# An audio tower on one core: GpSimd's input differences and VectorE's combine are put at other places in the step

### What does this kernel compute?

```python
# x (16, 375, 256); three taps at delays 0, 3, 6 -> 369 frames of 256
h = concat(x[:, 0:369], x[:, 3:372], x[:, 6:375]) @ W.T + b
z = layernorm(h)
gate, u = split(z @ Wi.T)                      # 2 x 384
u = causal_conv(u, conv_w, taps=4) + conv_b
forget, inp = split(u @ Wg.T + bg)
alpha = exp(-8 * softplus(forget_base) * sigmoid(forget))
xt = sqrt(1 - alpha**2 + 1e-6) * sigmoid(inp) * u
s = scan(s = alpha * s + xt)                   # along the 369 frames
h = h + (gelu(gate) * s) @ Wo.T
h = h + gelu(layernorm(h) @ bw1.T + b1) @ bw2.T + b2   # bw: binarized weights
```

### What does the change do?

The differences of sequence `i + 2` are formed in step `i` itself, behind a new wait for `xt_ready`, which VectorE raises when the scaled input of sequence `i` is done and the scans begin; before, they were formed one step earlier, behind the low part of another sequence. On VectorE the combine of the same sequence moves from ahead of the input term to behind `gated`, ahead of `y_low`. In step 1 the two were in these places already, apart from the wait.

```diff
@@ def x_differences(n, p):
                 pool.wait_ge(in_x[p], 8 * (n - p) + 16)
                 pool.wait_ge(x_split, n)
+                pool.wait_ge(xt_ready, n - 1)
                 x = x_raw[:, p]
@@ GpSimd, body(i, p):
                 if at(i, 0):
                     split_x(2, p)
-                if at(i, 1):
-                    x_differences(3, 1)
                 if not at(i, 0) and exists(i + 2):
+                    x_differences(i + 2, p)
                     terms_low(i + 2)
-                if not at(i, 0) and exists(i + 3):
-                    x_differences(i + 3, 1 - p)
                 if not at(i, 0):
                     residual(i, p)
@@ VectorE, body(i, p):
                 if not at(i, 1):
-                    if exists(i + 2):
-                        x_combine(i + 2, p)
                     input_term(i)
                 scale_input(i, 0, 2)
                 scale_input(i, 2, 3)
@@
                 recur(i, range(1, KH))
                 gated(i, p)
-                if at(i, 1):
-                    x_combine(3, 1)
+                if exists(i + 2):
+                    x_combine(i + 2, p)
                 y_low(i)
```

### What does the profiler show before the change?

The page is one execution under the profiler, slowest core; times in us unless marked ns, Lnnn a source line. Parts: engine busy times, 40 slices in busy tenths (PEclk is TensorE's granted clock), DMA queues, the critical chain, the costliest instruction groups (busy, mean ns, idle before and its releaser), DMA issues.

```text
span 641.0 us, 10539 instructions
## 1 busy us (share of the span) xinstructions
PE 599.2 (93%) x3976; PEld 575.4 (90%) x3976; DVE 545.3 (85%) x1184; ACT 438.8 (68%) x646; POOL 215.3 (34%) x213
## 2 busy tenths in 40 slices
PE   9998698999999999999999999999999999999895
PEld 8897697989999899999989999999989999999785
DVE  5875889889899988889889888989988898988764
ACT  5687674866858596685859578585958768685842
POOL 4313434316061432507043350704334070410230
PEclk9999889999999999999999999999999999999988
DMA  8300000101001010100101010010101000000001
GB/s 321 121 1 25 0 1 1 48 2 30 21 1 48 1 49 2 34 15 2 48 2 49 1 36 13 3 48 1 49 0 42 8 6 20 1 24 1 25 1 47
DMA packets 5918, 18.38 MB, mean 29 GB/s; under 512 B 582, under 2 KB 951, under 8 KB 5484
## 3 DMA queue, kind: packets, MB, share of 16 engines
q1 hardware_dynamic: 5580, 17.43, 8.3%
q10 hardware_dynamic: 288, 0.28, 0.1%
HBM read 11.67 MB, written 6.05 MB: 28 GB/s over the span
## 4 chain that ended last, share of the span: by engine, by line
DVE 37%; issue 20%; POOL 18%; ACT 16%; PE 7%; DMA 1%; ACTq 0%; DVEq 0%; POOLq 0%; SPq 0%
PE ps L1188 7%; POOL v_l L390 6%; ACT g_h L648 5%; DVE state L975 4%; POOL rstd L404 4%; ACT uc L570 4%; DVE xn L909 3%; DVE state L968 3%; DVE state L981 3%; DVE stats L829 3%; DVE state L955 2%; ACT v_h L528 2%; DVE xa_l L915 2%; DVE sums L1014 2%; DVE xb_l L961 2%
## 5 line engine op out<-in xcount | busy, mean ns | idle before, releaser
L390 POOL TENSOR_TENSOR v_l<-v,v_h 128x1230 fp32r<-128x1230 f32 x13 | 38.0, 2924 | 221.4 <-ACT v_h L528 221.4
L1188 PE MATMUL ps<-u_h,wg_h 128*128 128x370 f32 x288 | 101.1, 351 | 7.3 <-DVE u_l L950 5.7
L1188 PE MATMUL ps<-u_l,wg_h 128*128 128x370 f32 x288 | 95.6, 332 | 0.0
L1188 PE MATMUL ps<-u_h,wg_l 128*128 128x370 f32 x288 | 95.4, 331 | 0.0
L1188 PE MATMUL ps<-xb_h,w_sign 128*128 128x370 f32 x256 | 88.2, 345 | 2.9 <-DVE xb_l L961 2.8
L1188 PE MATMUL ps<-w_sign,g_l 128*123 128x256 f32 x384 | 89.3, 281 | 0.0
L1188 PE MATMUL ps<-w_sign,g_h 128*123 128x256 f32 x384 | 89.2, 281 | 0.0
L1188 PE MATMUL ps<-xb_l,w_sign 128*128 128x370 f32 x256 | 86.5, 338 | 0.0
L930 DVE SCALAR_TENSOR_TENSOR uc<-ps,par,uc 128x368 f32<-128x368 f32 (+2 forms) x144 | 77.0, 593 | 2.0 <-ACT uc L570 1.6
L404 POOL TENSOR_TENSOR rstd<-var_eps,mhalf 123x3 f32<-123x3 f32 (+2 forms) x46 | 35.9, 780 | 124.3 <-DVE var_eps L901 124.3
L639 ACT ACTIVATE g<-ps,par,alpha 128x369 f32<-128x369 f32 x128 | 75.2, 695 | 2.4 <-PE ps L1188 2.4
(11 more groups left out here) (174 smaller groups left out, 1649.7 us busy)
## 6 DMA issues: line engine op xcount, KB each, us to landing
x_raw<-xT SPq DMA_DIRECT2D x16, 375.0 KB, 8.9
out<-sums SPq DMA_DIRECT2D x15, 369.0 KB
g<-wgT SPq DMA_DIRECT2D x1, 1152.0 KB, 10.6
sums<-w1T SPq DMA_DIRECT2D x1, 1024.0 KB, 6.2
g<-w2T SPq DMA_DIRECT2D x1, 1024.0 KB, 5.1
sums<-wtokT SPq DMA_DIRECT2D x2, 384.0 KB, 6.4
uc<-wiT SPq DMA_DIRECT2D x1, 768.0 KB, 8.5
beta<-woT SPq DMA_DIRECT2D x1, 384.0 KB, 7.8
```

Of the source, the lines that this page charges most:

```text
L390: pool.tensor_tensor(v_l[:, :, :, :].rearrange("p j k t -> p (j k t)"), v[:, :, :, :].rearrange("p j k t -> p (j k t)"), raw(v_h[:, :, :, ...
L1188: ins = pe.matmul(acc, a, b, start=(first and k == 0), stop=(last and k == len(pairs) - 1))
```

### How fast was the old version?

| what | before |
|---|---|
| median time | 640.26 us |
| the profiled execution | 642.84 us, span 641.0 us |
| granted clock, mean | 0.984 |
| TensorE busy | 599.2 us (93%) |
| VectorE busy | 545.3 us (85%) |
| ScalarE busy | 438.8 us (68%) |
| GpSimd busy | 215.3 us (34%) |

### Did it help?

Faster: a run takes 1.3% less time than it did.

The kernel after takes 632.19 us, the median of 4 runs (630.83 to 632.43), beside 640.37 us for the kernel before (4 runs, 640.24 to 640.54): a ratio of 0.9868, 95% interval 0.9851 to 0.9885. It is 8.2 us faster. The profiled execution took 632.34 us, with a span of 630.5 us and a mean granted clock of 0.987. The profiled execution before had a span of 641.0 us at 0.984, so these two are 10.5 us apart, more than the medians.

What follows compares the result with a forecast made beforehand. It took the step as a ring of TensorE and VectorE, about 37 us long, held at `u_l` and `xa_l`. 1.0 + 0.55 - 0.4 = about 1.2 us a step over 12 steps made 14 us: 626 us, range 617 to 637.

Steps and rivals of the forecast that it cites:

- a saving of 1.0 us a step at `u_l`: Low part of `u`, VectorE: without GpSimd's differences beside it, three chunks save 1.5 us; TensorE stops waiting, gaining about 1.0 us.
- a saving of 0.55 us at the combine: VectorE before the scans: the combine no longer delays the input term, 0.55 us; behind the gated state it costs nothing.
- a charge of 0.4 us at the scans: Scans and perhaps the start of gating: GpSimd's differences, 3 to 4 us, now beside them, allowed 0.4 us a step.
- The way and the range: Whole kernel: faster by over 0.2% with chance 0.82, and a time within 617 to 637 us.
- TensorE's weight loads waited 16.8 us in all for `u_l`: TensorE before the forget gates: the profile's wait for `u_l`, cited for the gain of about 1.0 us a step.
- Its 1.00 us for each difference beside `u_l`: GpSimd beside `u_l`: differences take 1.00 us each, read as both engines slowing each other when both read two SBUF operands.
- it should leave room on the ports: Pair of scans on VectorE: at 1.74 us, about 2.4 ns an element, it should leave GpSimd room; 0.4 us a step allowed.
- The way to the other side: Scans and gating slowed as `u_l` is, delaying the output projection: 0.5 us a step lost, 646 us; chance slower 0.13.
- the 3.1 us feared: Scans and gating in the slower case: differences add 2.6 us for the three scans and 0.5 us for gating.

### Why was the prediction right in kind and too large in size?

The prediction said 626 us, within 617 to 637, from a saving of 1.0 us a step at `u_l`, a saving of 0.55 us at the combine and a charge of 0.4 us at the scans, over 12 steps. The change was measured at 632.19 us against 640.37, 8.2 us faster instead of 14. The way and the range held, but not for the reasons given the most weight: the differences' move, 0.6 of the 1.15 us a step in the sum, brought about 0.1 us, and the combine's move nearly all.

The main cause of the gain is the combine's move off VectorE's way to the scans. With that move alone, the differences left where they were, the kernel took 633.57 us against 640.10: 6.5 of the 8.2 us. The mechanism was as forecast: with the combine ahead of it the input term started 0.6 us after the last input gate had been written, and behind the gating it fits into the time in which VectorE would wait for ScalarE's copy. VectorE now waits for the last gate (0.7 us), the hole of 1.49 us ahead of `y_low` closes without `y_low` coming later, `xa_l` comes earlier, and TensorE's waits for it between 140 and 540 us fall from 7.9 to 0.5 us. The mean step shrinks from 37.00 to 36.46 us: the 0.55 us forecast measured 0.54.

That taking the differences away from `u_l` would help was also right, and was sized too low: 1.0 us a step. `u_l` fell from a mean of 911 to 535 ns, and with the differences cut to two columns at their old place the kernel took 622.90 us, 17.2 us less, or about 1.4 us in each of the 12 steps with an overlap. The prediction's own figure had this size: TensorE's weight loads waited 16.8 us in all for `u_l`, 1.4 us a step, and with the short differences no steady step has such a wait. Its 1.00 us for each difference beside `u_l` was one row's; the five of that step take 0.62 to 1.01 us.

The step that failed is the charge of 0.4 us for putting the differences beside the scans, "it should leave room on the ports". It measured 1.2 us: the kernel after took 632.19 us, and 617.48 us with its differences cut to two columns, 14.7 us over 12 steps. The reasoning took a scan's slow pace of 2.4 ns an element as a sign that it leaves GpSimd room. The trace shows otherwise: the pair of scans takes 2.46 us beside the differences and 1.73 without them, the gating 1.55 us and 1.31, and the differences themselves are stretched from 4.1 to 6.1 us, so that the combine also waits 0.51 us for the last of them. `y_low` comes late, and TensorE waits 1.35 us a step ahead of the output projection, where it had not waited in the steady steps before. The slow pace gave no room: even a difference cut to 128x4 was listed with 0.79 us beside a scan of 0.93 us and ended with it, where the next one took 0.20 us.

This is what the Trainium skill says on the page "SBUF — State Buffer", section "SBUF: two separate sides": the pair of ports that VectorE and GpSimd share is an exclusive lock held for the whole instruction, and two SBUF inputs on VectorE contend with a GpSimd operation that reads SBUF. The trace agrees: a difference that starts beside a scan is listed with 1.24 to 1.34 us, about the scan's 0.9 us and a part of its own, beside 0.62 us for one that meets no such operation.

So the two halves of the differences' move nearly cancel: 1.4 us a step taken back at `u_l`, 1.2 us a step paid at the scans. The net worth is 1.4 us in all between the kernel with the combine alone moved and the kernel after (633.57 and 632.19 us), which their intervals don't tell from zero, where the sum had 0.6 us a step, 7 us. That missing amount is nearly all of the 6 us between forecast and result. The terms as measured don't add up exactly, for they aren't independent: with short differences at either place the second arrangement is 5.4 us faster, and with whole differences beside `u_l` the combine's move gave 6.5 us.

The way to the other side, that scans and gating would be slowed as `u_l` was and cost more than was saved, was half true: the slowing came, 0.7 us for the pair of scans and 0.24 us for the gating instead of the 3.1 us feared. With the combine's wait of 0.51 us that is about the 1.5 us that VectorE saved on `u_l`, and not more. Nor did the place among the operations with two SBUF operands matter: with the differences started as early as GpSimd was free, beside the input term and its scaling, the kernel took 631.80 us, the scaling 2.2 instead of 1.38 us, and TensorE's wait stood at `xa_l` (14.5 us in 11 steps) instead of at `y_low` (14.8 us). What did matter is the hole that the combine fills: put behind `y_low` instead, it left VectorE idle for 1.46 us again and the kernel took 635.67 us, 3.5 us more than the kernel after (on another chip, where the kernel before took 641.73 us), with a step 0.27 us longer.

### What carries over to other kernels?

Move work on an in-order engine out of a stretch in which another engine's result is already there, and into one where the engine waits anyway: the gain is read from two rows, the late start here and the idle time there. When GpSimd's work with SBUF operands is moved from beside one VectorE operation with two SBUF operands to beside another, count its cost at the new place as at the old one until a run says otherwise; the scan here, slow as it is, left no gap for it. A cheap test of such an overlap's price is to cut GpSimd's instructions to a few columns and leave all waits as they are: here it showed 17 us at one place and 15 at the other, more than the whole change brought. Such a run gives an upper bound, since GpSimd's own time goes with the overlap.

### What did the runs show of the hardware?

Two behaviours were not expected. A scan with both inputs in SBUF, 0.93 us alone, was listed with up to 1376 ns (median 1161) beside GpSimd's differences, although it moves less than 60% as many elements a microsecond as a subtraction does (369 in 0.93 us beside 369 in 0.535 us). GpSimd is held in its turn: with the combine behind `y_low` its `v_l` started beside a `g_l` subtraction of 0.92 us and took 3.56 us instead of 2.93. And `xa_l`, which reads one operand from PSUM, kept its mean of 523 to 528 ns a chunk in every run, with a difference beside it or not; so did the convolution's six operations with one PSUM operand (3.12 to 3.13 us), beside GpSimd's `v_l` of 2.9 us. The Trainium skill has this on the page "SBUF — State Buffer", section "Who interferes with whom": a VectorE instruction with at most one SBUF input doesn't contend with GpSimd outside the modes in which it uses both pairs of ports. These rows agree. The differences placed beside such operations alone were not tried; whether enough of them follow one another in a step to hold all five stays open.
